# Two layers of a graph network on one core: the first layer as (A g) W in place of A (g W), with h kept on chip and x1 spilled

## Chip, cores and metric

The kernel runs on one core of a Trainium2 chip. The metric is the device time of one execution in microseconds, as the median of its runs; lower is better.

## The reference, cut to what matters

```python
# x (4096, 128) and adj (4096, 4096), f32; adj is sparse with values in 0.05..1 and a full diagonal
h = relu(layernorm(x))                       # g in this text
x = x + relu(adj @ (h @ W) + b)              # x1 in this text
h = relu(layernorm(x))
# second layer: node_support = (adj - diag) @ h through a GRU cell; three attention heads over
# the edges of adj (softmax along a row of e = leaky_relu of sums over the signed neighbours),
# each head: (att * adj) @ (h @ gat_W[k]); their mean through a second GRU cell
x = x + diag(adj) * (edge_output + node_output)
```

## The kernel before

The first layer goes over 8 chunks of 512 destination nodes. For each chunk, 32 tiles of 128 source nodes are multiplied: the stationary operand is a tile of S = g W, the moving one 128x512 of adjT, loaded in groups of two tiles (512 KB) into a ring of four. ScalarE takes the sign of every group and VectorE packs it into one byte an edge (`codes`), for the masks of the second layer. In chunk 0 the tiles of S are made on the way, in four rounds of eight tiles: VectorE normalises x, TensorE transposes it, ScalarE copies it out, TensorE multiplies it by W, ScalarE copies it out. While a later chunk is multiplied, the result of the one ahead of it is finished: relu with the bias on ScalarE, transpose to the natural layout, residual and statistics on VectorE, normalised h, transpose of h, projection. h and its transpose are stored to memory, and h is loaded back for the second layer, which multiplies masks and then, for most of the time, weighted adjacency tiles with h.

Of the kernel before, what the change touches and what calls it, by code (L numbers as in the profile page):

```python
# [28 lines left out]
F32 = mybir.dt.float32  # L29
# [9 lines left out]
P = 128  # L39
# [40 lines left out]
OWN1 = 1 + 2 * QT + 5 + QT + NG1  # L80
# [21 lines left out]
def build(nc, ins, out):  # L102
    ctx = ExitStack()
    with ctx:
# [7 lines left out]
        h_dram = nc.dram_tensor("h_scratch", (NC, P, QT * P), F32)  # L112
        hT_dram = nc.dram_tensor("hT_scratch", (NC, P, CH), F32)
        guard_dram = nc.dram_tensor("guard_scratch", (HEADS, N), F32)
        rden_dram = nc.dram_tensor("rden_scratch", (HEADS, N), F32)
# [6 lines left out]
        x1 = sb("x1", [P, NT, P], F32)  # L122
# [7 lines left out]
        b0 = sb("b0", [P, 1], F32)  # L130
# [22 lines left out]
        ww = gx[:, :, :].rearrange("p a b -> p (a b)")[:, 0:NT * KG]  # L153
# [15 lines left out]
        h = over((NT, P))  # L169
# [8 lines left out]

        slots = [S[:, 4 * i:4 * i + 4, :].rearrange("p t j -> p (t j)") for i in range(8)] + \
# [17 lines left out]
        gatw = oT[:, 0:HEADS * P].rearrange("p (k d) -> p k d", k=HEADS)  # L197
# [27 lines left out]
        rstd = small[:, 320:352]  # L225
        u6 = vecs[:, 0:NT * 6].rearrange("p (t s) -> p t s", t=NT)
# [21 lines left out]
        g0_ready = sem("g0_ready")  # L248
        g0T_done = sem("g0T_done")
        g0T_ready = sem("g0T_ready")  # L250
        S_done = sem("S_done")
        S_ready = sem("S_ready")
# [4 lines left out]
        oT_ready = sem("oT_ready")  # L257
        o_nat = sem("o_nat")
        h_ready = sem("h_ready")
        h_stored = sem("h_stored")  # L260
# [17 lines left out]
        h_in = sem("h_in")  # L278
# [56 lines left out]
        def _(sp):  # L335
            def load_x(i):
                part = slice(i * RT, (i + 1) * RT)
                sp.dma_start(x1[:, part, :], x_v[:, part, :]).then_inc(xin_done[i], 16)
# [5 lines left out]
            for b in range(2):  # L344
                sp.dma_start(x1[:, b * QT:(b + 1) * QT, :], x_v[:, b * QT:(b + 1) * QT, :]).then_inc(x0_in[b], 16)
# [7 lines left out]
            sp.dma_start(b0[:, :], ins["L0_gnn_b"].rearrange("(p o) -> p o", o=1)).then_inc(consts_in, 16)  # L353
# [5 lines left out]
            def steady(jc, groups):  # L359
                for g in range(groups):  # L360
# [4 lines left out]
                    if ahead < NG1:  # L365
                        sp.dma_start(ring1[:, ahead % RING1, :, :],
                                     aT_v[ds(jc, 1), :, ahead * GRP1:(ahead + 1) * GRP1, :].rearrange("o p t j -> (o p) t j"))\
                          .then_inc(a1_in[ahead % RING1], 16)
                    else:
                        ahead -= NG1  # L370
                        sp.dma_start(ring1[:, ahead % RING1, :, :],
                                     aT_v[ds(jc + 1, 1), :, ahead * GRP1:(ahead + 1) * GRP1, :].rearrange("o p t j -> (o p) t j"))\
                          .then_inc(a1_in[ahead % RING1], 16)

            with sp.Fori(0, NC - 1) as jc:
                steady(jc, NG1)
            steady(NC - 1, NG1 - RING1)
# [15 lines left out]
            h_src = h_dram[:, :, :].rearrange("c p j -> p c j")  # L393
            h_dst = h.rearrange("p (c q) d -> p c (q d)", c=NC)
            with sp.If(wide > 0):

                sp.wait_ge(wide_done, 1)
                sp.dma_start(ngB[:, 0:HEADS, :], guard_dram[:, 0:CH].partition_broadcast(P)).then_inc(ng0_in, 16)
                sp.wait_ge(ng0_in, 16)
                sp.sem_inc(ng0_ready, HEADS)  # L400
                for g in range(RING):
                    load4(0, g, g)
                sp.dma_start(h_dst, h_src).then_inc(h_in, 16)
            with sp.Else():
# [4 lines left out]
                sp.wait_ge(mask_ready, NT + -(-(RING * GRP * CH * 4 + NT * P * 4) // N))  # L409
                sp.dma_start(h_dst, h_src).then_inc(h_in, 16)  # L410
# [17 lines left out]
            def chunk_loads(c, groups, first=False, last=False):  # L428
                for g in groups:
# [26 lines left out]
        def _(pe):  # L456
# [35 lines left out]
            def transpose_h(done):  # L492
                pe.wait_ge(h_ready, done)
                for q in range(QT):
                    last = nc.tensor.transpose(bank[2][:, q * P:(q + 1) * P], gx[:, q, :], ident[:, :])
                last.then_inc(hT_done, 1)

            def project(done):
                pe.wait_ge(hT_ready, done)
# [24 lines left out]
            def chunk1(jc, into):  # L524
                products(jc, range(0, 2), into)
                to_natural(jc)
                products(jc, range(2, 8), into)
                transpose_h(jc)
                products(jc, range(8, 12), into)
                project(jc)  # L530
                products(jc, range(12, NG1), into)

            with pe.Fori(0, NC // 2 - 1) as m:
                chunk1(m * 2 + 1, OUT[1])
                chunk1(m * 2 + 2, OUT[0])
            chunk1(NC - 1, OUT[1])
            to_natural(NC)
            transpose_h(NC)
            project(NC)
# [72 lines left out]
            with pe.If(wide > 0):  # L612
# [8 lines left out]
                pe.wait_ge(h_in, 16)  # L621
                for it in range(AHEAD):
                    a4_support(0, it)
            with pe.Else():
                pe.wait_ge(h_in, 16)
# [61 lines left out]
        def _(act):  # L687
# [6 lines left out]
            def take_out(done, out_of):  # L694
                act.wait_ge(a1_used_pe, done * NG1)
                nc.scalar.activation(oT[:, :], bank[out_of][:, :], ACT.Relu, bias=b0[:, 0:1]).then_inc(oT_ready, 1)

            def root(done):
                act.wait_ge(var_ready, done)
                nc.scalar.activation(sq[:, 0:QT], sd[:, 0:QT], ACT.Sqrt).then_inc(sqrt_ready, 1)  # L700

            def take_hT(done):
                act.wait_ge(hT_done, done)
                act.wait_ge(hT_stored, done * 16)
                nc.scalar.copy(gT[:, 0, :], bank[2][:, :]).then_inc(hT_ready, 1)
                act.wait_ge(h_ready, done)
                act.dma_start(h_dram[ds(done - 1, 1), :, :].rearrange("o p j -> (o p) j"),
                              gx[:, 0:QT, :].rearrange("p q d -> p (q d)")).then_inc(h_stored, 16)
                act.wait_ge(hT_ready, done)
                act.dma_start(hT_dram[ds(done - 1, 1), :, :].rearrange("o p j -> (o p) j"), gT[:, 0, :]).then_inc(hT_stored, 16)  # L710
# [741 lines left out]
```

## Time and profile before

| what | value |
|---|---|
| runs | 1384.6 us median (1382.25 to 1384.64) |
| span of the profiled execution | 1381.3 us |
| TensorE matmul busy | 1311.6 us (95%) |
| VectorE busy | 1182.5 us (86%) |
| ScalarE busy | 693.0 us (50%) |
| GpSimd busy | 147.8 us (11%) |
| GB/s in the first eight slices of 34.5 us | 207 212 293 297 291 306 288 228 |
| transferred | 160.88 MB, mean 116 GB/s |

Busy time is the time in which an engine has an instruction in work, as a share of the span. The first layer lies in the first eight of the 40 slices; the first product instruction starts at 18.54 us and the last at 271.7 us. A product of f32 tiles is two TensorE instructions.

### The profile page before, as it was taken

How to read it: one execution, taken by the hardware profiler on the slowest of the kernel's cores; microseconds unless marked ns; L12 is line 12 of the kernel's file. 1: busy time of each engine (PE TensorE's matmuls, PEld its weight loads, DVE VectorE, ACT ScalarE, POOL GpSimd, SP SyncE). 2: the span in 40 equal slices, each digit the busy share in tenths (PEclk: the TensorE clock that was granted, in tenths of full speed). 3: DMA queues.
4: the chain of work that ended last, by engine and by line, in shares of the span. 5: the costliest groups of instructions: out<-in, count | busy, mean ns of one | idle time of the engine just before them, and what ended most of it. 6: DMA issues, size and time to landing. Idle time of an engine off the chain costs nothing.

```text
span 1381.3 us, 19724 instructions
## 1 busy us (share of the span) xinstructions
PE 1311.6 (95%) x5124; PEld 621.5 (45%) x5124; DVE 1182.5 (86%) x2430; ACT 693.0 (50%) x1014; POOL 147.8 (11%) x96
## 2 busy tenths in 40 slices
PE   6999999886897999999999999999999999999997
PEld 3544444376543444444444444444444444444443
DVE  7677767788799879997998899799979979997994
ACT  3555555500256445554555465455545545554561
POOL 0000000002014111111010110011011101111000
PEclk9999999957998999999999999999999999999998
DMA  6688888614014211521332132114114211521100
GB/s 207 212 293 297 291 306 288 228 45 173 13 62 132 99 61 62 129 86 61 94 106 75 61 107 96 53 70 133 62 65 124 86 61 61 128 86 61 61 16 8
DMA packets 48705, 160.88 MB, mean 116 GB/s; under 512 B 4640, under 2 KB 14176, under 8 KB 40416
## 3 DMA queue, kind: packets, MB, share of 16 engines
q1 hardware_dynamic: 42080, 153.69, 34.5%
q10 hardware_dynamic: 6528, 6.29, 1.3%
q14 instruction: 84, 0.69, 0.2%
q8 instruction: 13, 0.21, 0.1%
HBM read 153.58 MB, written 6.39 MB: 116 GB/s over the span
## 4 chain that ended last, share of the span: by engine, by line
PE 73%; DVE 15%; issue 4%; DMA 4%; POOL 1%; ACT 1%; DVEq 1%; SPq 0%; ACTq 0%; POOLq 0%
PE bank L594 40%; PE bank L582 12%; PE bank L482 9%; PE bank L552 4%; DVE big L1222 4%; DVE big L1235 4%; DMA ring<-in_adjT 3%; PE bank L636 3%; PE bank L646 1%; DVE big L910 1%; POOL big L1390 1%; PE bank L651 1%; PE bank L662 1%; DVE gx L891 1%; ACT sgn L692 1%
## 5 line engine op out<-in xcount | busy, mean ns | idle before, releaser
L594 PE MATMUL bank<-big 128*128 128x512 f32 x1536 | 704.1, 595 | 6.5 <-DVE big L1235 6.5
L811 ACT ACTIVATE big<-big,vecs 128x512 f32<-128x512 f32 x768 | 499.6, 713 | 354.3 <-DVE big L1222 354.3
L1235 DVE TENSOR_TENSOR big<-big 128x512 f32<-128x512 f32 x768 | 482.8, 685 | 6.7 <-PE bank L594 6.4
L594 PEld LDWEIGHTS bank<-big 128*128 128x128 f32 x1536 | 290.9, 191 | 382.9 <-issue 303.2
L1222 DVE TENSOR_SCALAR big<-big,vecs 128x512 f32 (+1 forms) x768 | 382.6, 555 | 10.6 <-issue 10.2
L582 PE MATMUL bank<-big 128*128 128x512 f32 x512 | 261.3, 594 | 10.1 <-POOL big L1390 9.3
L482 PE MATMUL bank<-ring,S 128*128 128x512 f32 x512 | 226.8, 596 | 4.7 <-ACT S L726 3.4
L1390 POOL TENSOR_TENSOR big<-big,small 128x512 f32<-128x512 f32 x64 | 115.4, 1803 | 618.5 <-DMA big<-in_adjT 618.5
L692 ACT ACTIVATE sgn<-ring 128x1024 bf16<-128x1024 f32 x128 | 132.2, 1053 | 58.5 <-DMA ring<-in_adjT 34.7
L582 PEld LDWEIGHTS bank<-big 128*128 128x128 f32 x512 | 96.7, 190 | 128.9 <-issue 118.8
L482 PEld LDWEIGHTS bank<-ring,S 128*128 128x128 f32 x512 | 94.5, 190 | 116.0 <-issue 100.3
L910 DVE TENSOR_SCALAR big<-sgn 128x1024 bf16 (+1 forms) x128 | 88.4, 691 | 50.0 <-ACT sgn L692 48.6
L1252 DVE TENSOR_SCALAR ring<-bank,small 128x512 f32<-128x512 f32 x15 | 11.3, 751 | 74.3 <-PE bank L655 74.3
L915 DVE TENSOR_TENSOR wsum<-wsum,big 128x256 uint32<-128x256 uint32 x128 | 54.5, 426 | 16.8 <-DVE big L910 2.1
L992 DVE TENSOR_SCALAR S<-big 128x1024 uint32 (+1 forms) x64 | 46.8, 736 | 3.6 <-issue 3.3
L636 PE MATMUL bank<-S,sgn 128*128 128x512 f32 x96 | 43.8, 592 | 0.0
L552 PE MATMUL bank<-ring,S 128*128 128x54 bf16 x1024 | 30.2, 189 | 12.6 <-DVE ring L1049 12.1
L829 ACT ACTIVATE S<-bank,small 128x512 f32<-128x512 f32 x15 | 10.3, 687 | 56.8 <-PE bank L651 31.3
L552 PEld LDWEIGHTS bank<-ring,S 128*128 128x128 fp8e4 x1024 | 29.5, 98 | 13.2 <-issue 12.8
L1400 POOL TENSOR_TENSOR ring<-S,ring 128x512 f32<-128x512 f32 x14 | 18.6, 1330 | 156.8 <-ACT ring L835 156.8
L552 PE MATMUL bank<-mvU,S 128*128 128x21 bf16 x1024 | 28.3, 180 | 2.7 <-DVE mvU L1049 2.6
L552 PEld LDWEIGHTS bank<-mvU,S 128*128 128x128 fp8e4 x1024 | 28.0, 104 | 3.1 <-issue 2.7
(163 smaller groups left out, 444.3 us busy)
## 6 DMA issues: line engine op xcount, KB each, us to landing
ring<-in_adjT SPq DMA_DIRECT2D x128, 512.0 KB, 4.4
big<-in_adjT SPq DMA_DIRECT2D x64, 1024.0 KB, 4.8
big<-rden_scratch SPq DMA_DIRECT2D x8, 768.0 KB, 12.5
big<-guard_scratch SPq DMA_DIRECT2D x7, 768.0 KB, 8.4
h_scratch<-gx ACTq DMA_DIRECT2D x8, 256.0 KB, 5.3
hT_scratch<-gT ACTq DMA_DIRECT2D x8, 256.0 KB, 4.7
big<-h_scratch SPq DMA_DIRECT2D x1, 2048.0 KB, 11.2
S<-hT_scratch SPq DMA_DIRECT2D x8, 256.0 KB, 5.6
```

The source lines that it names most:

```text
L482: last = nc.tensor.matmul(bank[into][:, :], S[:, it, :], ring1[:, g % RING1, r, :], start=(it == 0), stop=(it == NT - 1))
L552: last = nc.tensor.matmul(bank[b][:, 0:cols], masks[:, b * sides + s, it, :], moving[:, s, it, :], start=(s == 0 and it == 0), stop=(s == ...
L582: nc.tensor.matmul(bank[3][:, :], h[:, it, :], a4[:, g % RING, r, :], start=(it == 0), stop=(it == NT - 1))
L594: last = nc.tensor.matmul(bank[k][:, :], h[:, it, :], wgt[:, it % RING, k, :], start=(it == 0), stop=(it == NT - 1))
L636: nc.tensor.matmul(bank[b][:, :], whh[:, cell, gate, :], hTc, start=True, stop=(gate == 2))
L692: nc.scalar.activation(sgn[:, g % 2, :], ring1[:, g % RING1, :, :], ACT.Sign).then_inc(a1_used_act, 1)
L811: nc.scalar.activation(expo[:, it % 2, k, :], args[:, it % 2, k, :], ACT.Exp, bias=scores[:, it, k:k + 1]).then_inc(e_ready, 1)
L910: nc.vector.tensor_scalar(codes8[:, ds(jc * QT, QT), g * GRP1:(g + 1) * GRP1, :].rearrange("p n t j -> p t n j"), sgn[:, g % 2, :].rearran ...
L915: own.step(nc.vector.tensor_tensor(any_bits, any_bits, code32[:, ds(jc * QT, QT), g * GRP1:(g + 1) * GRP1, :], ALU.bitwise_or), wait=False)
L1222: nc.vector.tensor_scalar(arg, row, caps[:, it, k:k + 1], None, ALU.min).then_inc(arg4_ready, 1)
L1235: nc.vector.tensor_tensor(wgt[:, it % RING, k, :], expo[:, it % 2, k, :], a4[:, (it // GRP) % RING, it % GRP, :], ALU.mult)\
L1390: nc.gpsimd.tensor_tensor(blocks, blocks, m[:, None, :].to_broadcast([P, GRP, P]), ALU.mult).then_inc(a4_clean, 1)
```

## The change

S now holds x and then g in the natural layout: VectorE normalises the first four tiles and ScalarE the other 28, in one activation each. TensorE multiplies g with adjT directly. For each chunk the result z is copied out by ScalarE, and a product with z as the stationary operand and W as the moving one gives z W in the natural layout. Bias, relu and residual are two VectorE operations. x is read a second time, by chunk, into a double buffer; x1 is stored from there and loaded again by chunk in the second layer. h is written to its own buffer. The loops over the chunks are written out.

```diff
-        x1 = sb("x1", [P, NT, P], F32)
+        h = sb("h", [P, NT, P], F32)
...
-        gx = sb("gx", [P, QT * 2, P], F32)
+        xr = sb("xr", [P, 2, QT, P], F32)
         gT = sb("gT", [P, 2, CH], F32)
-        oT = sb("oT", [P, CH], F32)
+        zT = sb("zT", [P, CH], F32)
...
-        h = over((NT, P))
+        x1c = over((QT, P))
...
+            def load_xr(jc):
+
+                if jc >= 2:
+                    sp.wait_ge(x1_stored, 16 * (jc - 1))
+                sp.dma_start(xr[:, jc % 2, :, :], x_v[:, jc * QT:(jc + 1) * QT, :]).then_inc(xr_in[jc % 2], 16)
...
-                sp.wait_ge(mask_ready, NT + -(-(RING * GRP * CH * 4 + NT * P * 4) // N))
-                sp.dma_start(h_dst, h_src).then_inc(h_in, 16)
...
+                            sp.wait_ge(ot_ready, c)
                         sp.dma_start(hTc, hT_dram[ds(c, 1), :, :].rearrange("o p j -> (o p) j")).then_inc(hT_in, 16)
+                        sp.dma_start(x1c, x1_dram[ds(c, 1), :, :].rearrange("o p (q d) -> (o p) q d", q=QT)).then_inc(x1c_in, 16)
...
-            def transpose_x(i):
-                for b in range(2):
-                    pe.wait_ge(g0_ready, 2 * i + b + 1)
-                    for q in range(QT):
-                        last = nc.tensor.transpose(bank[4 + b][:, q * P:(q + 1) * P], gx[:, b * QT + q, :], ident[:, :])
-                    last.then_inc(g0T_done, 1)
-
-            def support(i):
-                for b in range(2):
-                    pe.wait_ge(g0T_ready, 2 * i + b + 1)
-                    for q in range(QT):
-                        last = nc.tensor.matmul(bank[2 + b][:, q * P:(q + 1) * P], gT[:, b, q * P:(q + 1) * P], w0[:, :],
-                                                start=True, stop=True)
-                    last.then_inc(S_done, 1)
-
-
-            def products(jc, groups, into):
+            def products(jc, groups):
                 for g in groups:
                     pe.wait_ge(a1_in[g % RING1], jc * (16 * NG1 // RING1) + 16 * (g // RING1 + 1))
                     for r in range(GRP1):
                         it = g * GRP1 + r
-                        last = nc.tensor.matmul(bank[into][:, :], S[:, it, :], ring1[:, g % RING1, r, :],
+                        if jc == 0 and it == 0:
+                            pe.wait_ge(g0_first, 1)
+                        if jc == 0 and it >= QT:
+                            pe.wait_ge(g0_ready, it - QT + 1)
+                        last = nc.tensor.matmul(bank[OUT[jc % 2]][:, :], S[:, it, :], ring1[:, g % RING1, r, :],
                                                 start=(it == 0), stop=(it == NT - 1))
                     last.then_inc(a1_used_pe, 1)
 
-            def to_natural(done):
-                pe.wait_ge(oT_ready, done)
+            def apply_w0(jc):
+                pe.wait_ge(z_ready, jc + 1)
                 for q in range(QT):
-                    last = nc.tensor.transpose(bank[1][:, q * P:(q + 1) * P], oT[:, q * P:(q + 1) * P], ident[:, :])
+                    last = nc.tensor.matmul(bank[1][:, q * P:(q + 1) * P], zT[:, q * P:(q + 1) * P], w0[:, :],
+                                            start=True, stop=True)
                 last.then_inc(o_nat, 1)
...
-            transpose_x(0)
-            support(0)
-            for i in range(ROUNDS):
-                pe.wait_ge(S_ready, 2 * (i + 1))
-                products(0, range(i * RG, i * RG + RG // 2), OUT[0])
-                if i + 1 < ROUNDS:
-                    transpose_x(i + 1)
-                products(0, range(i * RG + RG // 2, (i + 1) * RG), OUT[0])
-                if i + 1 < ROUNDS:
-                    support(i + 1)
+            products(0, range(NG1))
...
-            def take_out(done, out_of):
-                act.wait_ge(a1_used_pe, done * NG1)
-                nc.scalar.activation(oT[:, :], bank[out_of][:, :], ACT.Relu, bias=b0[:, 0:1]).then_inc(oT_ready, 1)
-
-            def root(done):
-                act.wait_ge(var_ready, done)
+            def take_z(jc):
+                act.wait_ge(a1_used_pe, (jc + 1) * NG1)
+                if jc > 0:
+                    act.wait_ge(o_nat, jc)
+                nc.scalar.copy(zT[:, :], bank[OUT[jc % 2]][:, :]).then_inc(z_ready, 1)
+
+            def root(jc):
+                act.wait_ge(var_ready, jc + 1 + ROUNDS)
                 nc.scalar.activation(sq[:, 0:QT], sd[:, 0:QT], ACT.Sqrt).then_inc(sqrt_ready, 1)
 
-            def take_hT(done):
-                act.wait_ge(hT_done, done)
-                act.wait_ge(hT_stored, done * 16)
+            def store_x1(jc):
+                act.wait_ge(x1_ready, jc + 1)
+                act.dma_start(x1_dram[jc], xr[:, jc % 2, :, :].rearrange("p q d -> p (q d)")).then_inc(x1_stored, 16)
...
-            def take_gT(i):
-                for b in range(2):
-                    act.wait_ge(g0T_done, 2 * i + b + 1)
-                    nc.scalar.copy(gT[:, b, :], bank[4 + b][:, :]).then_inc(g0T_ready, 1)
-
-            def take_S(i):
-                for b in range(2):
-                    act.wait_ge(S_done, 2 * i + b + 1)
-                    at = (2 * i + b) * QT
-                    nc.scalar.copy(S[:, at:at + QT, :], bank[2 + b][:, :].rearrange("p (q d) -> p q d", q=QT))\
-                      .then_inc(S_ready, 1)
-
 
             act.wait_ge(const_ready, 1)
             nc.scalar.activation(tops[:, 84:85], ident[:, 0:1], ACT.Sqrt, scale=0.0)
+            def normalise_x(tiles):
+                for t in tiles:
+                    act.wait_ge(shift_ready, t // RT + 1)
+                    nc.scalar.activation(S[:, t, :], S[:, t, :], ACT.Relu, scale=rstd[:, t:t + 1], bias=shift[:, t:t + 1])\
+                      .then_inc(g0_ready, 1)
+
             roots(0)
+            normalise_x(range(QT, RT))
...
             def normalise_x(i):
                 dve.wait_ge(var_ready, i + 1)
                 dve.wait_ge(sqrt_ready, i + 1)
                 inverse_root(i * RT, RT)
-                for b in range(2):
-                    at = i * RT + b * QT
-                    if i > 0:
-                        dve.wait_ge(g0T_done, 2 * (i - 1) + b + 1)
-                    ln_relu(b * QT, lambda q: x1[:, at + q, :], lambda q: mv[:, at + q, 0:1],
-                            lambda q: rstd[:, at + q:at + q + 1])
-                    nc.vector.tensor_scalar(gx[:, b * QT:(b + 1) * QT, :], gx[:, b * QT:(b + 1) * QT, :], 0.0, None, ALU.max)\
-                      .then_inc(g0_ready, 1)
+                at = i * RT
+                nc.vector.scalar_tensor_tensor(shift[:, at:at + RT], mv[:, at:at + RT, 0], -1.0, rstd[:, at:at + RT],
+                                               ALU.mult, ALU.mult).then_inc(shift_ready, 1)
+                if i == 0:
+                    tile = lambda q: S[:, q, :]
+                    ln_relu(tile, tile, lambda q: mv[:, q, 0:1], lambda q: rstd[:, q:q + 1])
+                    nc.vector.tensor_scalar(S[:, 0:QT, :], S[:, 0:QT, :], 0.0, None, ALU.max).then_inc(g0_first, 1)
...
-            def residual(done):
-                dve.wait_ge(o_nat, done)
-                c = x1[:, ds(done * QT - QT, QT), :]
-                own.step(nc.vector.tensor_tensor(c, c, bank[1][:, :].rearrange("p (q d) -> p q d", q=QT), ALU.add))
-                own.stand()
+            def residual(jc):
+                c = xr[:, jc % 2, :, :]
+                dve.wait_ge(o_nat, jc + 1)
+                own.step(nc.vector.tensor_tensor(biased, bank[1][:, :].rearrange("p (q d) -> p q d", q=QT),
+                                                 b0[:, None, :].to_broadcast([P, QT, P]), ALU.add))
+                dve.wait_ge(xr_in[jc % 2], 16 * (jc // 2 + 1))
+                nc.vector.scalar_tensor_tensor(c, biased, 0.0, c, ALU.max, ALU.add).then_inc(x1_ready, 1)
+                dve.wait_ge(x1_ready, jc + 1)
                 for q in range(QT):
-                    own.step(nc.vector.bn_stats(stats[:, q, :], x1[:, ds(done * QT - QT + q, 1), :]), wait=(q == QT - 1))
-                own.stand()
+                    own.step(nc.vector.bn_stats(stats[:, q, :], c[:, q, :]), wait=(q == QT - 1))
                 for q in range(QT):
                     own.step(nc.vector.bn_aggr(mv[:, q, :], stats[:, q, :]), wait=(q == QT - 1))
                 variance(0, QT)
```

## Rows read from the trace of the kernel before

**Rows 1.** Timeline of TensorE, 0 to 80 us: start, us, instruction, idle before.
```profile
9.54 1.09 PE L465 MATMUL bank<-ident,gx 128*128 128x128 f32 x4 [9.54 <-DVE gx L904]
...
18.54 3.70 PE L482 MATMUL bank<-ring,S 128*128 128x512 f32 x8 [0.68 <-ACT S L726]
...
59.45 3.69 PE L482 MATMUL bank<-ring,S 128*128 128x512 f32 x8 [0.47 <-ACT V L752]
```

**Rows 2.** Waits in 60 to 262 us: who waited for whom, total, times, longest.
```profile
ACT sgn L692 <- DMA ring<-in_adjT: 31.9, 46, 2.5
...
PEld bank L482 <- DMA ring<-in_adjT: 11.0, 28, 1.7
PEld bank L495 <- DVE gx L937: 9.5, 7, 2.0
```

**Rows 3.** Chain of work that ended last, 240 to 460 us: start, us, what.
```profile
273.75 0.70 DVE x L921
```

More of the change, by code:

```diff
@@ L79 @@
 OWN4 = 6
-OWN1 = 1 + 2 * QT + 5 + QT + NG1
 class Chain:
@@ L109, in sem @@
             return ctx.enter_context(nc.semaphore(name))
-        h_dram = nc.dram_tensor("h_scratch", (NC, P, QT * P), F32)
         hT_dram = nc.dram_tensor("hT_scratch", (NC, P, CH), F32)
         guard_dram = nc.dram_tensor("guard_scratch", (HEADS, N), F32)
+        x1_dram = nc.dram_tensor("x1_scratch", (NC, P, QT * P), F32)
         rden_dram = nc.dram_tensor("rden_scratch", (HEADS, N), F32)
@@ L129, in build @@
         w0 = sb("w0", [P, P], F32)
-        b0 = sb("b0", [P, 1], F32)
+        b0 = sb("b0", [P, P], F32)
         wT = sb("wT", [P, HEADS, P], F32)
@@ L152, in build @@
         t2 = wsum[:, :, :].rearrange("p t c -> p (t c)")
-        ww = gx[:, :, :].rearrange("p a b -> p (a b)")[:, 0:NT * KG]
+        ww = xr[:, :, :, :].rearrange("p a q b -> p (a q b)")[:, 0:NT * KG]
         mvU = sb("mvU", [P, 2, NT, 21], BF16)
@@ L177, in build @@
         assert place[0] <= NT * N
+        biased = gT[:, 1, :].rearrange("p (q d) -> p q d", q=QT)
         slots = [S[:, 4 * i:4 * i + 4, :].rearrange("p t j -> p (t j)") for i in range(8)] + \
@@ L196, in build @@
             .rearrange("p (c g d) -> p c g d", c=2, g=3)
-        gatw = oT[:, 0:HEADS * P].rearrange("p (k d) -> p k d", k=HEADS)
+        gatw = zT[:, 0:HEADS * P].rearrange("p (k d) -> p k d", k=HEADS)
         offdiag = small[:, 0:(2 * NC - 1) * P // 2].bitcast(BF16)
@@ L225, in build @@
         rstd = small[:, 320:352]
+        shift = small[:, 352:384]
         u6 = vecs[:, 0:NT * 6].rearrange("p (t s) -> p t s", t=NT)
@@ L247, in build @@
         sqrt_ready = sem("sqrt_ready")
[L248 to L252, printed above, removed]
+        g0_first, g0_ready = sem("g0_first"), sem("g0_ready")
+        shift_ready = sem("shift_ready")
+        z_ready = sem("z_ready")
         a1_in = [sem(f"a1_in{i}") for i in range(RING1)]
@@ L256, in build @@
         code_ready = sem("code_ready")
-        oT_ready = sem("oT_ready")
+        xr_in = [sem(f"xr_in{i}") for i in range(2)]
+        x1_ready, x1_stored, x1c_in = sem("x1_ready"), sem("x1_stored"), sem("x1c_in")
         o_nat = sem("o_nat")
         h_ready = sem("h_ready")
-        h_stored = sem("h_stored")
         hT_done = sem("hT_done")
@@ L277, in build @@
         guard_stored = sem("guard_stored")
-        h_in = sem("h_in")
         hT_in = sem("hT_in")
@@ L337, in load_x @@
                 part = slice(i * RT, (i + 1) * RT)
-                sp.dma_start(x1[:, part, :], x_v[:, part, :]).then_inc(xin_done[i], 16)
+                sp.dma_start(S[:, part, :], x_v[:, part, :]).then_inc(xin_done[i], 16)
             def load1(jc, g):
@@ L344, in _ @@
             for b in range(2):
-                sp.dma_start(x1[:, b * QT:(b + 1) * QT, :], x_v[:, b * QT:(b + 1) * QT, :]).then_inc(x0_in[b], 16)
+                sp.dma_start(S[:, b * QT:(b + 1) * QT, :], x_v[:, b * QT:(b + 1) * QT, :]).then_inc(x0_in[b], 16)
             sp.dma_start(w0[:, :], ins["L0_gnn_W"]).then_inc(w0_in, 16)
@@ L352, in _ @@
             load1(0, 2)
-            sp.dma_start(b0[:, :], ins["L0_gnn_b"].rearrange("(p o) -> p o", o=1)).then_inc(consts_in, 16)
+            sp.dma_start(b0[:, :], ins["L0_gnn_b"].rearrange("(o d) -> o d", o=1).partition_broadcast(P)).then_inc(consts_in, 16)
             sp.dma_start(wT[:, :, :], ins["gat_WT"].rearrange("k e d -> e k d")).then_inc(consts_in, 16)
@@ L357, in _ @@
             sp.dma_start(dg, ins["diag"]).then_inc(xdg_in, 16)
-            def steady(jc, groups):
-                for g in range(groups):
+            def load_xr(jc):
+                if jc >= 2:
+                    sp.wait_ge(x1_stored, 16 * (jc - 1))
+                sp.dma_start(xr[:, jc % 2, :, :], x_v[:, jc * QT:(jc + 1) * QT, :]).then_inc(xr_in[jc % 2], 16)
+            for jc in range(NC):
+                load_xr(jc)
+                for g in range(NG1 if jc + 1 < NC else NG1 - RING1):
                     sp.wait_ge(a1_used_pe, jc * NG1 + (g + 1))
@@ L364, in steady @@
                     ahead = g + RING1
[L365 to L377, printed above, removed]
+                    load1(jc + ahead // NG1, ahead % NG1)
             sp.wait_ge(hT_stored, 16 + 16 * NC)
@@ L481, in products, with transpose_h, project @@
                         it = g * GRP1 + r
-                        last = nc.tensor.matmul(bank[into][:, :], S[:, it, :], ring1[:, g % RING1, r, :],
+                        if jc == 0 and it == 0:
[3 more added lines that the diff above has]
+                        last = nc.tensor.matmul(bank[OUT[jc % 2]][:, :], S[:, it, :], ring1[:, g % RING1, r, :],
                                                 start=(it == 0), stop=(it == NT - 1))
                     last.then_inc(a1_used_pe, 1)
-            def to_natural(done):
-                pe.wait_ge(oT_ready, done)
+            def apply_w0(jc):
+                pe.wait_ge(z_ready, jc + 1)
                 for q in range(QT):
-                    last = nc.tensor.transpose(bank[1][:, q * P:(q + 1) * P], oT[:, q * P:(q + 1) * P], ident[:, :])
+                    last = nc.tensor.matmul(bank[1][:, q * P:(q + 1) * P], zT[:, q * P:(q + 1) * P], w0[:, :],
+                                            start=True, stop=True)
                 last.then_inc(o_nat, 1)
-            def transpose_h(done):
-                pe.wait_ge(h_ready, done)
+            def transpose_h(jc):
+                pe.wait_ge(h_ready, jc + 1)
                 for q in range(QT):
-                    last = nc.tensor.transpose(bank[2][:, q * P:(q + 1) * P], gx[:, q, :], ident[:, :])
+                    last = nc.tensor.transpose(bank[2][:, q * P:(q + 1) * P], h[:, jc * QT + q, :], ident[:, :])
                 last.then_inc(hT_done, 1)
-            def project(done):
-                pe.wait_ge(hT_ready, done)
+            def project(jc):
+                pe.wait_ge(hT_ready, jc + 1)
                 for q in range(QT):
@@ L523, in _ @@
             pe.wait_ge(v_ready, 1)
[L524 to L539, printed above, removed]
+            for jc in range(1, NC):
+                products(jc, range(0, 2))
+                apply_w0(jc - 1)
+                products(jc, range(2, 8))
+                transpose_h(jc - 1)
+                products(jc, range(8, 12))
+                project(jc - 1)
+                products(jc, range(12, NG1))
+            apply_w0(NC - 1)
+            transpose_h(NC - 1)
+            project(NC - 1)
             def mask_products(moving, cols, turn0, sides):
@@ L620, in _ @@
                     last.then_inc(wide_total, 1)
-                pe.wait_ge(h_in, 16)
                 for it in range(AHEAD):
@@ L624, in _ @@
             with pe.Else():
-                pe.wait_ge(h_in, 16)
                 pe.wait_ge(sums_taken, MASKS + 2 * NT)
@@ L692, in signs, with take_hT @@
                     nc.scalar.activation(sgn[:, g % 2, :], ring1[:, g % RING1, :, :], ACT.Sign).then_inc(a1_used_act, 1)
-            def take_out(done, out_of):
-                act.wait_ge(a1_used_pe, done * NG1)
-                nc.scalar.activation(oT[:, :], bank[out_of][:, :], ACT.Relu, bias=b0[:, 0:1]).then_inc(oT_ready, 1)
-            def root(done):
-                act.wait_ge(var_ready, done)
-                nc.scalar.activation(sq[:, 0:QT], sd[:, 0:QT], ACT.Sqrt).then_inc(sqrt_ready, 1)
-            def take_hT(done):
-                act.wait_ge(hT_done, done)
-                act.wait_ge(hT_stored, done * 16)
-                nc.scalar.copy(gT[:, 0, :], bank[2][:, :]).then_inc(hT_ready, 1)
[L706 to L710, printed above, removed]
+            def take_z(jc):
[5 more added lines that the diff above has]
+                act.wait_ge(var_ready, jc + 1 + ROUNDS)
+                nc.scalar.activation(sq[:, 0:QT], sd[:, 0:QT], ACT.Sqrt).then_inc(sqrt_ready, 1)
+            def store_x1(jc):
+                act.wait_ge(x1_ready, jc + 1)
+                act.dma_start(x1_dram[jc], xr[:, jc % 2, :, :].rearrange("p q d -> p (q d)")).then_inc(x1_stored, 16)
+            def take_hT(jc):
+                act.wait_ge(hT_done, jc + 1)
+                act.wait_ge(hT_stored, (jc + 1) * 16)
+                nc.scalar.copy(gT[:, 0, :], bank[2][:, :]).then_inc(hT_ready, 1)
+                act.wait_ge(hT_ready, jc + 1)
+                act.dma_start(hT_dram[jc], gT[:, 0, :]).then_inc(hT_stored, 16)
             def roots(i):
@@ L730, in _ @@
             act.wait_ge(const_ready, 1)
             nc.scalar.activation(tops[:, 84:85], ident[:, 0:1], ACT.Sqrt, scale=0.0)
+            def normalise_x(tiles):
[3 more added lines that the diff above has]
+                      .then_inc(g0_ready, 1)
             roots(0)
+            normalise_x(range(QT, RT))
+            signs(0, range(0, 1))
@@ L733, in _ @@
             roots(1)
-            take_gT(0)
-            take_S(0)
+            signs(0, range(1, 2))
+            normalise_x(range(RT, 2 * RT))
+            signs(0, range(2, 4))
             roots(2)
-            signs(0, range(0, 2))
+            signs(0, range(4, 5))
+            normalise_x(range(2 * RT, 3 * RT))
+            signs(0, range(5, 8))
             roots(3)
-            take_gT(1)
-            signs(0, range(2, 4))
-            take_S(1)
-            signs(0, range(4, 6))
-            take_gT(2)
@@ L744, in _ @@
-            signs(0, range(6, 8))
-            take_S(2)
-            signs(0, range(8, 10))
-            take_gT(3)
-            signs(0, range(10, 12))
-            take_S(3)
-            signs(0, range(12, NG1))
+            normalise_x(range(3 * RT, NT))
+            signs(0, range(8, NG1))
             act.wait_ge(v_done, 1)
             nc.scalar.copy(V[:, :], bank[7][:, 0:6]).then_inc(v_ready, 1)
-            def chunk1(jc, before):
-                take_out(jc, before)
+            for jc in range(1, NC):
+                take_z(jc - 1)
@@ L756, in chunk1 @@
                 signs(jc, range(0, 5))
-                root(jc + ROUNDS)
+                root(jc - 1)
+                store_x1(jc - 1)
                 signs(jc, range(5, 10))
-                take_hT(jc)
+                take_hT(jc - 1)
                 signs(jc, range(10, NG1))
-            with act.Fori(0, NC // 2 - 1) as m:
-                chunk1(m * 2 + 1, OUT[0])
-                chunk1(m * 2 + 2, OUT[1])
-            chunk1(NC - 1, OUT[0])
-            take_out(NC, OUT[1])
-            root(NC + ROUNDS)
@@ L768, in _ @@
-            take_hT(NC)
-            act.wait_ge(h_stored, 16 + 16 * NC)
+            take_z(NC - 1)
+            root(NC - 1)
+            store_x1(NC - 1)
+            take_hT(NC - 1)
+            act.wait_ge(x1_stored, 16 * NC)
             nc.scalar.activation(tops[:, 84:85], b0[:, 0:1], ACT.Exp, scale=0.0)
@@ L871, in stats_of_x @@
                         dve.wait_ge(x0_in[t // QT], 16)
-                    own.step(nc.vector.bn_stats(stats[:, t, :], x1[:, t, :]), wait=(t == (i + 1) * RT - 1))
+                    own.step(nc.vector.bn_stats(stats[:, t, :], S[:, t, :]), wait=(t == (i + 1) * RT - 1))
                 for t in range(i * RT, (i + 1) * RT):
@@ L887, in inverse_root, with ln_relu @@
                 own.step(nc.vector.reciprocal(inv, root))
-            def ln_relu(dst0, src, mean, scale):
+            def ln_relu(dst, src, mean, scale):
                 for q in range(QT):
-                    own.step(nc.vector.tensor_scalar(gx[:, dst0 + q, :], src(q), mean(q), scale(q),
+                    own.step(nc.vector.tensor_scalar(dst(q), src(q), mean(q), scale(q),
                                                      ALU.subtract, ALU.mult), wait=(q == QT - 1))
@@ L910, in codes @@
                     nc.vector.tensor_scalar(
-                        codes8[:, ds(jc * QT, QT), g * GRP1:(g + 1) * GRP1, :].rearrange("p n t j -> p t n j"),
+                        codes8[:, jc * QT:(jc + 1) * QT, g * GRP1:(g + 1) * GRP1, :].rearrange("p n t j -> p t n j"),
                         sgn[:, g % 2, :].rearrange("p (t n j) -> p t n j", t=GRP1, n=QT), CODE_STEP, CODE_ZERO,
@@ L914, in codes @@
                     dve.wait_ge(code_ready, jc * NG1 + (g + 3))
-                    own.step(nc.vector.tensor_tensor(any_bits, any_bits, code32[:, ds(jc * QT, QT), g * GRP1:(g + 1) * GRP1, :],
+                    own.step(nc.vector.tensor_tensor(any_bits, any_bits, code32[:, jc * QT:(jc + 1) * QT, g * GRP1:(g + 1) * GRP1, :],
                                                      ALU.bitwise_or), wait=False)
-            def residual(done):
-                dve.wait_ge(o_nat, done)
-                c = x1[:, ds(done * QT - QT, QT), :]
-                own.step(nc.vector.tensor_tensor(c, c, bank[1][:, :].rearrange("p (q d) -> p q d", q=QT), ALU.add))
-                own.stand()
+            def residual(jc):
[6 more added lines that the diff above has]
+                dve.wait_ge(x1_ready, jc + 1)
                 for q in range(QT):
-                    own.step(nc.vector.bn_stats(stats[:, q, :], x1[:, ds(done * QT - QT + q, 1), :]), wait=(q == QT - 1))
-                own.stand()
+                    own.step(nc.vector.bn_stats(stats[:, q, :], c[:, q, :]), wait=(q == QT - 1))
                 for q in range(QT):
@@ L928, in residual, with normalise, take_u @@
                 variance(0, QT)
-            def normalise(done):
-                dve.wait_ge(var_ready, done + ROUNDS)
-                dve.wait_ge(sqrt_ready, done + ROUNDS)
+            def normalise(jc):
+                c = xr[:, jc % 2, :, :]
+                dve.wait_ge(var_ready, jc + 1 + ROUNDS)
+                dve.wait_ge(sqrt_ready, jc + 1 + ROUNDS)
                 inverse_root(0, QT)
-                dve.wait_ge(h_stored, done * 16)
-                ln_relu(0, lambda q: x1[:, ds(done * QT - QT + q, 1), :], lambda q: mv[:, q, 0:1],
+                ln_relu(lambda q: h[:, jc * QT + q, :], lambda q: c[:, q, :], lambda q: mv[:, q, 0:1],
                         lambda q: rstd[:, q:q + 1])
-                nc.vector.tensor_scalar(gx[:, 0:QT, :], gx[:, 0:QT, :], 0.0, None, ALU.max).then_inc(h_ready, 1)
-            def take_u(done):
-                dve.wait_ge(u_done, done)
-                nc.vector.tensor_copy(u6[:, ds(done * QT - QT, QT), :],
+                part = h[:, jc * QT:(jc + 1) * QT, :]
+                nc.vector.tensor_scalar(part, part, 0.0, None, ALU.max).then_inc(h_ready, 1)
+            def take_u(jc):
+                dve.wait_ge(u_done, jc + 1)
+                nc.vector.tensor_copy(u6[:, jc * QT:(jc + 1) * QT, :],
                                       bank[3][:, 0:32].rearrange("p (q s) -> p q s", q=QT)[:, :, 0:6]).then_inc(u_ready, 1)
@@ L947, in _ @@
             stats_of_x(1)
+            codes(0, range(0, 1))
+            normalise_x(1)
+            codes(0, range(1, 3))
             stats_of_x(2)
-            normalise_x(1)
-            codes(0, range(0, 2))
+            codes(0, range(3, 4))
+            normalise_x(2)
+            codes(0, range(4, 6))
             stats_of_x(3)
-            normalise_x(2)
-            codes(0, range(2, 4))
+            codes(0, range(6, 7))
             normalise_x(3)
-            codes(0, range(4, NG1))
-            dve.wait_ge(g0T_done, NC)
-            base = own.at
-            with dve.Fori(1, NC) as jc:
-                own.at = jc * OWN1 + (base - OWN1)
+            codes(0, range(7, NG1))
+            dve.wait_ge(consts_in, 48)
+            for jc in range(1, NC):
                 codes(jc, range(0, 4))
-                residual(jc)
+                residual(jc - 1)
                 codes(jc, range(4, 6))
-                normalise(jc)
+                normalise(jc - 1)
                 codes(jc, range(6, 13))
-                take_u(jc)
+                take_u(jc - 1)
                 codes(jc, range(13, NG1))
-            own.at = base + OWN1 * (NC - 1)
             dve.wait_ge(dve_own, own.at)
@@ L973, in _ @@
             nc.vector.tensor_scalar(tops[:, 80:81], tops[:, 80:81], 1.0, None, ALU.min).then_inc(neg_found, 1)
-            residual(NC)
+            residual(NC - 1)
             dve.wait_ge(neg_reduced, 1)
             nc.vector.tensor_copy(tops[:, 82:83].bitcast(I32), tops[:, 81:82]).then_inc(neg_known, 1)
-            normalise(NC)
+            normalise(NC - 1)
             dve.wait_ge(neg_known, 1)
@@ L1041, in _ @@
             masks_ahead(0, range(2))
-            take_u(NC)
+            take_u(NC - 1)
             def pieces(value, piece, rest, ready):
@@ L1271, in after @@
                     dve.wait_ge(yT_done, e)
+                    dve.wait_ge(x1c_in, e * 16)
                     dve.wait_ge(out_stored, e * 16)
@@ L1276, in after @@
                         ins_ = nc.vector.scalar_tensor_tensor(ot[:, q * P:(q + 1) * P], bank[4][:, q * P:(q + 1) * P],
-                                                              dg[:, ds(j, 1)], x1[:, ds(j, 1), :].rearrange("p o d -> p (o d)"),
+                                                              dg[:, ds(j, 1)], x1c[:, q, :],
                                                               ALU.mult, ALU.add)
@@ L1351, in _ @@
             nc.gpsimd.tensor_scalar(notI[:, :], ident[:, :], -255.0, 255.0, ALU.mult, ALU.add).then_inc(const_ready, 1)
-            pool.sem_inc(h_stored, 16)
             pool.sem_inc(hT_stored, 16)
```

3 lines of the change are left out of this document (removed).

## The prediction

> TensorE bounds the kernel nearly everywhere, but the change acts in the first stage, where two things hold it. In chunk 0 TensorE waits for its own stationary operand: it transposes normalised x from 9.54 us on, starts the products at 18.54 us and the next chunk at 59.45 us [rows 1]. That is 40.9 us for 64 product instructions; eight take 3.60 to 3.70 us, so the products alone are 29 us. In chunks 1 to 7, at 30.3 us each, transfers run near what they reach (288 to 306 GB/s a slice), and small waits remain: 11.0 us of weight loads and 31.9 us of ScalarE for adjT, and 9.5 us for the relu of normalised h [rows 2].
>
> The change takes transpose and W off x's way to the products. The first can start near 9.8 us, and TensorE would be through at about 39 us. But x, adjT and the ring ahead, about 13 MB, take 45 us at 290 GB/s, and VectorE's statistics and codes sum to some 35 us. So I put the start of chunk 1 at 45 us: 14 us won. The W products replace the transposes of the output, which adds at most 0.5 us per chunk.
>
> Given back: x is read twice, 2.1 MB more, 7 us at 290 GB/s if transfers alone bound, of which I count 3. The residual gets a second VectorE pass of about 0.7 us, like the one at 273.75 [rows 3], on the chain that releases the transpose of h: 5.6 us in eight chunks, of which I count 3. The load of h was not waited for, so its removal brings nothing; the late loads of x1 hide under the second layer. Sum: 1384.6 - 14 + 3 + 3 + 1 for the W products = 1377.6; written-out loops may give 1 to 2 back: 1376.
>
> It ends slower if the steady chunks pay all of this, 7 + 6 + 3 us, and chunk 0 wins only 12: 1389 us.
>
> I predict 1376 us, range 1367 to 1385; chances 0.72 faster, 0.15 same, 0.13 slower.

## The result, and the profile after

The changed kernel takes 1379.7 us (median of 8 runs, 1378.6 to 1381.7) where the kernel before takes 1384.2 us (median of 8 runs): a ratio of 0.9971, with a 95% interval of 0.9962 to 0.9981. It is faster by 4.5 us, which is 0.3%. The time lies in the range of the prediction (1367 to 1385 us), but that range takes in the time of the kernel before as well; the gain is about half of the 8.6 us that were forecast. The profiled execution has a span of 1378.0 us, 3.3 us less than before.

The timeline of TensorE after answers to [rows 1] (start, us, instruction, idle time before and its releaser):

```profile
9.42 5.12 PE L461 MATMUL bank<-ring,S 128*128 128x512 f32 x8 [9.42 <-DVE S L857]
15.05 1.98 PE L461 MATMUL bank<-ring,S 128*128 128x512 f32 x4 [0.51 <-DMA ring<-in_adjT]
18.36 10.97 PE L461 MATMUL bank<-ring,S 128*128 128x512 f32 x24 [1.33 <-DMA ring<-in_adjT]
31.74 7.25 PE L461 MATMUL bank<-ring,S 128*128 128x512 f32 x12 [2.41 <-DMA ring<-in_adjT]
41.84 2.61 PE L461 MATMUL bank<-ring,S 128*128 128x512 f32 x4 [2.85 <-DMA ring<-in_adjT]
...
52.42 3.70 PE L461 MATMUL bank<-ring,S 128*128 128x512 f32 x8 [0.25 <-ACT V L708]
...
267.11 1.16 PE L468 MATMUL bank<-w,zT 128*128 128x128 f32 x8 [0.68 <-ACT zT L662]
274.24 1.12 PE L475 MATMUL bank<-ident,h 128*128 128x128 f32 x4 [5.97 <-DVE h L892]
276.03 1.88 PE L481 MATMUL bank<-V,gT 128*128 128x6 f32 x8 [0.67 <-ACT gT L675]
280.94 28.34 PE L518 MATMUL bank<-mvU,S 128*128 128x21 bf16 x1024 [3.03 <-DVE mvU L1004]
```

The products start at 9.42 us instead of 18.54, a gain of 9.1 us. Chunk 1 starts at 52.42 instead of 59.45, so 7.0 us of it are left. In between TensorE waits for adjT. The same view of the kernel before, at the end of the first layer and at the first mask products:

```profile
273.05 0.66 PE L489 MATMUL bank<-ident,oT 128*128 128x128 f32 x4 [0.78 <-ACT oT L696]
279.20 1.12 PE L495 MATMUL bank<-ident,gx 128*128 128x128 f32 x4 [5.49 <-DVE gx L937]
...
285.51 28.41 PE L552 MATMUL bank<-mvU,S 128*128 128x21 bf16 x1024 [2.65 <-DVE mvU L1049]
```

The lead of the changed kernel at four places, from these rows:

| place | before, us | after, us | lead |
|---|---|---|---|
| first product of chunk 1 | 59.45 | 52.42 | 7.0 |
| output of the last chunk goes to the natural layout | 273.05 | 267.11 | 5.9 |
| first mask products | 285.51 | 280.94 | 4.6 |
| end of the span | 1381.3 | 1378.0 | 3.3 |

Chunks 1 to 7 give back 1.1 us. In them TensorE is busy for 211.1 of 214.7 us, where it was busy for 207.7 of 213.6: the eight instructions of a chunk's products with W take 1.05 us where four transposes took 0.60, and this price is partly hidden, since TensorE's waits for normalised h fell from 4.3 to 2.0 us (60 to 262 us). Finishing the last chunk gives back 1.4 us, since nothing hides its chain; 1.0 us of it is gone when the transposes of h start (274.24 against 279.20 us). The products with W take 1.16 us where transposes took 0.66, and the residual has a second VectorE pass. The chain of waits shows that pass (start, us, what), where [rows 3] has one pass of 0.70:

```profile
268.30 0.70 DVE gT L873
269.03 0.70 DVE xr L876
```

### The profile page after: what moved, and what is told of

The parts are those of the page before. It is cut to its first block, busy times and chain, and to the rows that moved or that the text cites. A ratio compares the mean times of both kernels' runs of the same rounds, so it can differ in the third digit from the quotient of the medians.

```text
span 1378.0 us, 18673 instructions
## 1 busy us (share of the span) xinstructions
PE 1309.7 (95%) x5060; PEld 615.0 (45%) x5060; DVE 1179.0 (86%) x2407; ACT 695.4 (50%) x1026; POOL 144.2 (10%) x96
## 4 chain that ended last, share of the span: by engine, by line
PE 75%; DVE 15%; issue 4%; DMA 3%; ACT 2%; POOL 1%; DVEq 0%; ACTq 0%; POOLq 0%; SPq 0%
PE bank L560 40%; PE bank L548 12%; PE bank L461 10%; PE bank L518 4%; DVE big L1177 4%; DVE big L1190 3%; PE bank L600 3%; DMA ring<-in_adjT 3%; PE bank L610 1%; PE bank L615 1%; POOL big L1345 1%; ACT sgn L656 1%; PE bank L626 1%; DVE big L862 1%; ACT S L690 1%
## 5 line engine op out<-in xcount | busy, mean ns | idle before, releaser
L560 PE MATMUL bank<-big,h 128*128 128x512 f32 x1536 | 705.8, 596 | 6.7 <-DVE big L1190 6.7
L560 PEld LDWEIGHTS bank<-big,h 128*128 128x128 f32 x1536 | 291.5, 191 | 383.6 <-issue 307.9
L548 PE MATMUL bank<-big,h 128*128 128x512 f32 x512 | 261.5, 595 | 9.0 <-POOL big L1345 8.2
L461 PE MATMUL bank<-ring,S 128*128 128x512 f32 x512 | 232.4, 607 | 17.9 <-DVE S L857 9.4
L1345 POOL TENSOR_TENSOR big<-big,small 128x512 f32<-128x512 f32 x64 | 112.1, 1752 | 622.4 <-DMA big<-in_adjT 622.4
L548 PEld LDWEIGHTS bank<-big,h 128*128 128x128 f32 x512 | 97.0, 191 | 128.2 <-issue 118.2
L862 DVE TENSOR_SCALAR big<-sgn 128x1024 uint8<-128x1024 bf16 x128 | 88.4, 691 | 64.8 <-ACT sgn L656 63.6
```

The source lines that it names most:

```text
L461: last = nc.tensor.matmul(bank[OUT[jc % 2]][:, :], S[:, it, :], ring1[:, g % RING1, r, :], start=(it == 0), stop=(it == NT - 1))
L548: nc.tensor.matmul(bank[3][:, :], h[:, it, :], a4[:, g % RING, r, :], start=(it == 0), stop=(it == NT - 1))
L560: last = nc.tensor.matmul(bank[k][:, :], h[:, it, :], wgt[:, it % RING, k, :], start=(it == 0), stop=(it == NT - 1))
L862: nc.vector.tensor_scalar(codes8[:, jc * QT:(jc + 1) * QT, g * GRP1:(g + 1) * GRP1, :].rearrange("p n t j -> p t n j"), sgn[:, g % 2, :].r ...
L1345: nc.gpsimd.tensor_tensor(blocks, blocks, m[:, None, :].to_broadcast([P, GRP, P]), ALU.mult).then_inc(a4_clean, 1)
```

## What held chunk 0: the two traces

Who waited for whom in 10 to 45 us of the changed kernel (total, times, longest), first for all engines, then for the queue that issues the loads:

```profile
PEld bank L461 <- DMA ring<-in_adjT: 15.5, 10, 3.7
DVE big L862 <- ACT sgn L656: 9.8, 4, 3.1
...
PE bank L461 <- DMA ring<-in_adjT: 7.3, 5, 2.8
ACT small L682 <- DVE small L831: 5.4, 3, 2.3
ACT S L690 <- DVE small L852: 4.0, 3, 2.0
```

```profile
SPq L369 <- ACT sgn L656: 23.2, 11, 7.7
SPq L340 <- PE bank L461: 4.7, 5, 1.5
```

TensorE waits for transfers, but the transfers wait for ScalarE: the queue stands 23.2 us until a sign has freed a ring slot. The sum alone proves little, since in every kernel here the queue waits for slots (25.3 us in this window in the kernel before, for signs and for TensorE together, and 27.9 us in the changed one). What tells is the longest wait, 7.7 us, and whether DMA falls idle meanwhile. The windows (stretch, busy us and instructions of TensorE, its weight loads, VectorE, ScalarE and GpSimd; granted clock; share of DMA busy; GB/s) show that it does:

```profile
20.00:30.00 10.00, 9.19 (x21) 3.72 (x20) 6.52 (x31) 7.18 (x13) 0.00 (x0) 1.00 0.54 164
30.00:40.00 10.00, 7.25 (x12) 2.49 (x12) 6.48 (x28) 6.25 (x13) 0.00 (x0) 0.83 0.46 158
```

DMA is half idle, while VectorE and ScalarE are busy for 6 to 7 us of each 10, and TensorE for 9.2 and 7.3. The same stretches of the kernel before moved as little, with VectorE nearly full in the first of them:

```profile
20.00:30.00 10.00, 9.32 (x41) 5.50 (x40) 9.59 (x39) 5.63 (x9) 0.00 (x0) 1.00 0.56 168
30.00:40.00 10.00, 8.80 (x39) 5.21 (x37) 7.89 (x24) 5.27 (x9) 0.00 (x0) 1.00 0.55 156
```

One turn of the changed kernel's chain of work reads as follows (the turn ahead of it starts 10.0 us earlier, the one behind it 10.0 us later, with nearly the same rows):

```profile
19.27 1.56 DVE small L825 x8
20.86 0.65 DVE small L827 x8
21.53 0.17 DVE small L831
21.71 0.61 DVE big L862
22.37 0.31 issue
22.68 0.21 DVE small L836
...
24.00 0.36 issue
24.36 0.22 ACT S L690
24.57 0.17 issue
24.74 2.40 ACT S L690 x6
27.14 0.95 ACT sgn L656
28.12 0.71 DVE big L862
28.85 0.42 DVE wsum L867
29.28 1.57 DVE small L825 x8
```

VectorE takes statistics (L825, L827), packs a code, works out the scale of eight tiles (L836 on), ScalarE normalises eight tiles (L690) and takes the next sign, VectorE packs its code, and only behind that code, in its program's order, come the statistics of the next eight tiles. The two engines take turns: 19.27 to 29.28 us.

## The experiments

Theory A: the 7.0 us won in chunk 0 come from taking x's transposes, products with W and evictions off the way to the products; the 7 us missing are this loop. Rivals: transfers bound chunk 0 or the later chunks (B), TensorE's granted clock holds it (C), and the gain comes from ScalarE's share of the normalisation (D).

### The loop opened

The edit reorders chunk 0 on VectorE and ScalarE; the work and the bytes stay.

```diff
 # VectorE
             stats_of_x(0)
             normalise_x(0)
             stats_of_x(1)
-            codes(0, range(0, 1))
             normalise_x(1)
-            codes(0, range(1, 3))
+            codes(0, range(0, 2))
             stats_of_x(2)
-            codes(0, range(3, 4))
             normalise_x(2)
-            codes(0, range(4, 6))
+            codes(0, range(2, 4))
             stats_of_x(3)
-            codes(0, range(6, 7))
             normalise_x(3)
-            codes(0, range(7, NG1))
+            codes(0, range(4, NG1))
 # ScalarE, rounds 2 and 3: roots come earlier, normalisations in fours between single signs
-            signs(0, range(2, 4))
+            signs(0, range(2, 3))
             roots(2)
+            signs(0, range(3, 4))
+            normalise_x(range(2 * RT, 2 * RT + QT))
             signs(0, range(4, 5))
-            normalise_x(range(2 * RT, 3 * RT))
-            signs(0, range(5, 8))
+            normalise_x(range(2 * RT + QT, 3 * RT))
             roots(3)
...
```

> Same work and the same transfers as the changed kernel, but in chunk 0 the statistics, roots and scales of x run ahead of the codes that wait for ScalarE's signs. Theory A: chunk 0 is held by a loop between the two engines (statistics, code, scale, eight normalisations, sign, code, then the next statistics), three turns of exactly 10.0 us in the trace; with the loop opened chunk 1 starts at 42 to 46 us instead of 52.4, and the kernel is 6 to 9 us faster than the changed one, about 1372 us. Theory B: chunk 0 is held by what must be transferred (13 MB at about 290 GB/s); the bytes are the same, so chunk 1 starts at 51 to 53 us and the time stays within 1 us of 1379.7. Theory C: TensorE's lower granted clock (0.83 in 30 to 40 us) holds it; then the start moves only by the 1 to 2 us that the clock costs.

Measured: 1374.5 us (4 runs), ratio to the kernel before 0.9945 (0.9928 to 0.9961). Its timeline of TensorE:

```profile
37.11 7.13 PE L461 MATMUL bank<-ring,S 128*128 128x512 f32 x16 [0.52 <-DMA ring<-in_adjT]
44.08 1.40 PE L491 MATMUL bank<-av,wT 128*128 128x1 f32 x12
45.73 3.70 PE L461 MATMUL bank<-ring,S 128*128 128x512 f32 x8 [0.26 <-ACT V L712]
```

and its window and its load queue where the changed kernel has 158 GB/s and 23.2 us:

```profile
30.00:40.00 10.00, 7.98 (x18) 2.98 (x17) 7.01 (x13) 7.39 (x8) 0.00 (x0) 1.00 0.85 305
```

```profile
SPq L369 <- ACT sgn L656: 16.0, 11, 2.7
```

Chunk 1 starts at 45.73 us, 6.7 us earlier, with the same bytes. B is out for chunk 0 and A holds. The medians differ by 5.2 us, less than the 6 to 9 expected, and the spans of the profiled executions by 7.6, where the profiled one is the fastest of the four. The longest wait of the load queue for a sign fell from 7.7 to 2.7 us. The granted clock is 1.00 in this window where it was 0.83, and nothing was done to it but to shorten the waits of TensorE: the lower clock followed the loop and was not the cause (C). What it cost can be estimated from two rows: in the changed kernel the last twelve product instructions of chunk 0 on the chain (44.62 us, granted clock 0.50 up to 46 us) took 6.32 us, and here sixteen at full clock took 7.13, so twelve take 5.35. That is about 1.0 of the 6.7 us.

### x as it comes

In chunk 0 the statistics, roots and normalisation are left out; TensorE multiplies raw x when it has landed.

```diff
-            stats_of_x(0)
...
+            codes(0, range(NG1))
-            roots(0)
...
+            signs(0, range(NG1))
```

> Chunk 0 multiplies x as it comes: the statistics, roots and normalisation of x are left out, the bytes, signs and codes stay. Theory A: nothing but signs, codes, products and transfers is left, and chunk 1 starts at 40 to 45 us, which also shows how long the transfers alone take. Theory B: chunk 1 still starts at 51 us or later.

Measured in a single execution: chunk 1 starts at 43.09 us.

```profile
20.73 20.87 PE L461 MATMUL bank<-ring,S 128*128 128x512 f32 x48 [0.23 <-DMA ring<-in_adjT]
...
43.09 3.70 PE L461 MATMUL bank<-ring,S 128*128 128x512 f32 x8 [0.26 <-ACT V L696]
```

Transfers, signs, codes and products together need 43.1 us; the opened loop comes within 2.6 us of it. The load queue still waited 25.0 us for slots between 10 and 45 us, but never more than 2.1 us at a time, and DMA moved 302 GB/s from 30 to 40 us. The whole took 6115.7 us, because with this data the kernel went through its long branch for scores of a wide range behind the first layer; only the trace of chunk 0 is used.

### VectorE normalises everything again

One part of the change undone: all 32 tiles are normalised by VectorE. Its statistics again run one round ahead, as in the kernel before, so the order differs from the changed kernel too.

```diff
             def normalise_x(i):
-                nc.vector.scalar_tensor_tensor(shift[:, at:at + RT], ...
+                for b in range(2):
+                    ln_relu(tile, tile, ...)        # S in place, four tiles
+                    nc.vector.tensor_scalar(part, part, 0.0, None, ALU.max).then_inc(g0_ready, 1)
 # ScalarE
-            normalise_x(range(QT, RT))
...
+            roots(2)
+            signs(0, range(0, 2))
+            roots(3)
+            signs(0, range(2, NG1))
```

> The changed kernel with one of its parts undone: VectorE normalises all 32 tiles of x, in the order of the kernel before; ScalarE takes only roots and signs in chunk 0, and the transposes, the products with W and their evictions stay away. Theory A (the gain of 7 us in chunk 0 comes from taking TensorE's transposes and products with W and their evictions off the way of x): VectorE is through with its last normalisation near 35 us, the codes behind it release the last loads near 42 us, and chunk 1 starts at 49 to 52 us; the time is 1376 to 1381 us. Rival D (the gain comes from ScalarE having taken 28 of the normalisations off VectorE): chunk 1 starts at 56 to 59 us as in the kernel before, and the time goes back to 1383 to 1386 us.

Measured: 1381.3 us, ratio to the kernel before 0.9979 (0.9967 to 0.9991), and in the timeline of TensorE:

```profile
28.97 9.69 PE L459 MATMUL bank<-ring,S 128*128 128x512 f32 x16 [4.85 <-DMA ring<-in_adjT]
39.73 1.98 PE L459 MATMUL bank<-ring,S 128*128 128x512 f32 x4 [1.07 <-DMA ring<-in_adjT]
...
52.38 3.70 PE L459 MATMUL bank<-ring,S 128*128 128x512 f32 x8 [0.26 <-ACT V L698]
```

Chunk 1 starts at 52.38 us, where the changed kernel has 52.42. D is out: moving 28 normalisations to ScalarE won nothing as it is ordered, and the whole 7.1 us against 59.45 are there without it. That both kernels arrive within 0.04 us of each other is chance, since another thing holds this one: VectorE is busy for 9.55 to 9.59 us of each 10 between 10 and 40 us. The median lies 0.3 us above the expected range; the interval of its ratio overlaps that of the changed kernel (0.9962 to 0.9981).

### x read once

Six of the eight second reads of x are left out; the residual adds to what the buffer holds, and waits for the store of x1 from that buffer in place of the read.

```diff
-                load_xr(jc)
+                if jc < 2:
+                    load_xr(jc)
```

> Leaves out six of the eight second reads of x (1.6 MB); chunks 2 to 7 add their residual to what the buffer holds. If transfers bound chunks 1 to 7 (theory B), they take 4 to 6 us less in all than the 214.0 us of the changed kernel (52.42 to 266.47 us), and the time falls to about 1375. If the chain from ScalarE and TensorE bounds them (theory A), the second reads cost 0 to 2 us and the time stays at 1378 to 1380. Chunk 0 should not move in either.

Measured: 1378.7 us, ratio to the kernel before 0.9970 (0.9959 to 0.9981). Its timeline of TensorE:

```profile
52.17 3.70 PE L462 MATMUL bank<-ring,S 128*128 128x512 f32 x8 [0.25 <-ACT V L709]
...
265.27 1.16 PE L469 MATMUL bank<-w,zT 128*128 128x128 f32 x8 [0.68 <-ACT zT L663]
```

Chunks 1 to 7 take 213.1 us (52.17 to 265.27) where the changed kernel takes 214.7 (52.42 to 267.11; the 214.0 in the expectation ends at the copy ahead of that row) and the kernel before 213.6. Two more kernels that read x twice, the one with the opened loop and the one with VectorE alone, take 214.1 and 214.8 us. So the six reads cost 1.0 to 1.7 us by the traces, 0.2 to 0.3 us each; the medians differ by 1.0 us, within their spread. Of the two theories in the expectation the first (B, transfers bound the later chunks) is out: transfers are near the bound there, but do not set it alone.

## Why the prediction was right in direction and twice too large

The main cause of the outcome is chunk 0 of the first layer. Before, every tile of x went through a transpose on TensorE, a copy, a product with W and another copy ahead of its product with adjT. Now the first product starts at 9.4 us instead of 18.5 and the second chunk at 52.4 instead of 59.5: 7.0 us won, of which 3.3 are left in the span of the profiled executions; the medians differ by 4.5 us. The forecast saw 7 us more in this chunk. They were lost to VectorE and ScalarE taking turns: with only the order of their work changed, the second chunk started at 45.7 us, 6.7 us earlier.

- **Where the gain arises: right, and shown.** It was expected from taking the transposes and the products with W off the way. With VectorE normalising all tiles as before, and that detour gone, the second chunk started at 52.38 us, though VectorE was then busy for 9.6 us of each 10. ScalarE's share of the normalisation won nothing as it is ordered (52.42 us).
- **Its size: wrong, and this is the step that failed.** The prediction put the start of the second chunk (chunk 1) at 45 us, 14 us earlier than before, as the largest of what TensorE, the transfers and VectorE each have to do. The sums were sound: with statistics and normalisation left out, so that transfers, signs, codes and products are all that remains, chunk 1 started at 43.1 us, and VectorE was busy for 32.4 us up to chunk 1 where 35 were counted. But a sum for each engine holds no waiting of one for another. The changed order makes VectorE and ScalarE take turns, since the statistics of the next eight tiles stand behind a code that waits for a sign that waits for the normalisation of these eight. A turn is 10.0 us, about what the old turns through TensorE took. Signs come late, ring slots come free late, and the load queue stood up to 7.7 us at a time. Between 20 and 40 us DMA moved 158 to 164 GB/s, no more than in the kernel before (156 to 168), where the forecast had counted on 290. With the same work reordered so that statistics run ahead, DMA moved 305 GB/s from 30 to 40 us, chunk 1 started at 45.7 us and the kernel took 1374.5 us.
- **Second read of x: 3 us counted, 1.0 to 1.7 us measured.** With six of eight reads left out, chunks 1 to 7 took 213.1 us; in three kernels with all reads they took 214.1 to 214.8 us.
- **Second pass of the residual and the products with W: 3 and 1 us counted over all chunks.** All that chunks 1 to 7 gave back, the second reads among it, is 1.1 us. The products with W are the larger price there: TensorE was busy for 211.1 us in these chunks instead of 207.7. But its waits for normalised h fell from 4.3 to 2.0 us in spite of the second pass. In the last chunk, where nothing hides the chain, the pass is seen in full at 0.7 us and the products with W at 0.5 us more than the transposes; that chunk gave back 1.4 us. Written-out loops were counted as 1 to 2 us of gain; no run took them apart, and they may be why h came earlier in chunks 1 to 7.
- **The load of h and the late loads of x1: right.** The load of h was said to be off the path, and the stretch from the first mask products to the first attention products shows no gain (87.2 us before, 87.6 after). The loads of x1 were said to hide under the second layer, and no instruction waited for them in the trace.
- **The second layer: nothing was counted for it, and 1.3 us of the lead went there.** Of the 4.6 us at the first mask products 4.2 are left at the first attention products. TensorE's clock takes part in what follows. In the kernel before:

```profile
372.73 4.54 PE L594 MATMUL bank<-big 128*128 128x512 f32 x6 [3.85 <-DVE big L1235]
...
448.58 2.08 PE L582 MATMUL bank<-big 128*128 128x512 f32 x2 [9.29 <-POOL big L1390]
450.45 3.37 PE L594 MATMUL bank<-big 128*128 128x512 f32 x6
```

and in the changed kernel:

```profile
368.53 5.49 PE L560 MATMUL bank<-big,h 128*128 128x512 f32 x6 [3.75 <-DVE big L1190]
...
444.40 2.08 PE L548 MATMUL bank<-big,h 128*128 128x512 f32 x2 [8.23 <-POOL big L1345]
446.27 4.22 PE L560 MATMUL bank<-big,h 128*128 128x512 f32 x6
```

At the first attention products six matmuls took 5.49 us instead of 4.54 (2.74 at full clock); the granted clock was 0.50 from 368 to 374 us, where before it had been low from about 373 to 377. These 0.95 us came back at the wait for GpSimd, which ended 4.2 us ahead of the kernel before. The six matmuls behind that wait, again at the lower clock, took 4.22 us instead of 3.37, and 3.3 us of the lead are left. With six of the second reads of x left out the same two groups took 4.54 and 3.41 us. So where the clock rises moves from kernel to kernel, and no run settled what moves it.
- **Luck in the total.** The forecast won 14 us and gave 7 back; the traces show 7.0 us won and 3.7 given back (1.1, 1.4 and 1.3 us). The prices that came out lower hide nearly half of the error in chunk 0. Had they come as counted, nothing would have been left of the gain but what the written-out loops give.

The Trainium skill, in "PSUM — Partial Sum Buffer", section "Engine vs sequencer instructions", says that the queues of ScalarE and VectorE are strict first in, first out. The trace agrees: the statistics that begin at 29.28 us needed only x, which was there (with the order changed and x loaded as here, the same statistics began at 21.71 us), and stood behind a code that VectorE could not start until 28.12 us.

## What to carry to other kernels

When a change takes an engine out of a chain, do not take the largest sum of work as the new time: follow one turn through the in-order queues of the engines that stay, and look for an instruction that needs nothing but stands behind one that waits. Where a buffer is freed by a side task (here the signs), a late side task idles the transfers, and the trace then names DMA as what the main engine waits for; look at what the load queue itself waited for, at its longest wait and at DMA's share in that stretch before believing that transfers bound.

## What the runs showed that was not expected

- Turns of almost exactly 10.0 us (statistics at 9.27, 19.27 and 29.28 us), though VectorE was busy only 6.5 us and ScalarE 6.3 to 7.2 us of each 10.
- TensorE's granted clock averaged 0.83 of full speed in 30 to 40 us, so part of the time it was at the lower of its two levels (1.2 instead of 2.4 GHz; 0.50 from 34 to 36 us). TensorE had waited for the ring for 2.41 us up to 31.74 us. After its next wait, 2.85 us up to 41.84 us, the clock was 0.50 again from 44.62 to 46 us. With the statistics run ahead, and waits of 0.86 us and less in that stretch, it stayed at full speed.
- 256 KB more of reads per chunk, beside transfers that already ran near 300 GB/s, cost only 0.2 to 0.3 us each.
